# Two fused transformer layers: stack loads issued one step earlier, layer 1's first projections computed inside the second seam

### What is the reference?

```python
x = L0_attn_resid
x = x + _layernorm(_L0_attn_ref(_layernorm(x), Wq, Wk, Wv, Wo))      # 32 heads of 16, 8 kv heads, rope, causal
x = x + _layernorm(_L0_ffn_ref(_layernorm(x), ...))                  # 4-bit weights, silu(gate) * up, inner width 1376
x = x + _layernorm(_L1_attn_ref(_layernorm(x), w_q, w_k, w_v, w_o))  # 32 heads of 128, 8 kv heads, causal
x = x + _layernorm(_L1_ffn_ref(_layernorm(x), ...))                  # base matrix and top 2 of 8 LoRA experts

def _L1_attn_ref(hidden_states, w_q, w_k, w_v, w_o):
    q = (hidden_states @ w_q).reshape(B, S, Hkv, g, D)
    k = (hidden_states @ w_k).reshape(B, S, Hkv, D)
    v = (hidden_states @ w_v).reshape(B, S, Hkv, D)
    scores = jnp.einsum('bqhgd,bkhd->bhgqk', q, k) * scale
    scores = jnp.where(causal, scores, -jnp.inf)
    probs = jax.nn.softmax(scores, axis=-1)
    attn = jnp.einsum('bhgqk,bkhd->bqhgd', probs, v)
    return attn.reshape(B, S, Hq * D) @ w_o
```

### Which lines change?

There are three parts. The stack loads of layer 0's first 512 tokens are issued in step 6, k's and q's together. In the second seam, the weights of layer 1's first head are loaded before the feed-forward's tiles begin and split by GpSimd ahead of its part of the seam; VectorE adds the last four down products in steps 0 to 3 and not in 4 to 7; TensorE makes k, v and the first q of tokens 0 to 511 in pieces of nine products between the transposes of blocks 4 to 7, and those of tokens 512 to 1023 after them. They stand in slot 1 (k), slot 0 (v) and banks 0 and 1 (q) when the attention stage begins. There v comes first, then k and q, v's transposes, the first score block, and only then the second q. GpSimd and not VectorE zeroes the accumulator.

```diff
@@ project_layer0
-                    if s == TB - 1:
+                    if s == TB - 2:
                         load_k(0)
-                    if s == TB:
                         load_q(0)
@@ attention
-    start = [("K", 0), ("VT", 0), ("Q", 0), ("V", 0), ("V", 1), ("Q", 1)] if one else []
-    start += [("S", u, b) for u in range(AHEAD) for b in (3, 2, 1, 0)]
+    start = [("VT", 0), ("K", 0), ("Q", 0)]
+    MADE = len(start)
+    start += [("V", 0), ("V", 1), ("S", 0, 3), ("Q", 1)] + [("S", u, b) for u in range(AHEAD) for b in (3, 2, 1, 0) if (u, b) != (0, 3)]
...
             @block.gpsimd
...
+                pool.memset(acc[:, :, :], 0.0).then_inc(acc_zero, 1)
...
                     for n, (what, j) in enumerate(W_FIRST):
-                        prepare(0, what, j, n + 1, place_start)
+                        if n >= 2:
+                            prepare(0, what, j, n + 1, place_start)
...
             @block.scalar
+                    elif it == ("Q", 0):
+                        act.wait_ge(slot_full, full(g, n))
+                        for h in range(2):
+                            act.activation(qh[:, 0, h * HALF:(h + 1) * HALF], core.banks[h][:, :], ACT.Copy,
+                                           scale=-DH1 ** -0.5).then_inc(q_first_hi, 1)
...
             @block.vector
-                dve.memset(acc[:, :, :], 0.0).then_inc(acc_zero, 1)
-                dve.wait_ge(acc_zero, 1)
...
+                    elif it == ("Q", 0):
+                        dve.wait_ge(q_first_hi, 2)
+                        for h in range(2):
+                            cols = slice(h * HALF, (h + 1) * HALF)
+                            lo = dve.scalar_tensor_tensor(ql[:, 0, cols], core.banks[h][:, :], -DH1 ** -0.5,
+                                                          qh[:, 0, cols].bitcast(F32), ALU.mult, ALU.subtract)
+                        lo.then_inc(slot_free, 1)
...
             @block.tensor
-                pe.sem_inc(slot_full, N)
+                pe.sem_inc(slot_full, N + MADE)
...
-                for it in first:
+                for it in first[MADE:]:
                     item(0, place_start, it)
@@ swiglu
             @block.sync
+                for to, src in ahead:
+                    sp.dma_start(to, src).then_inc(ahead_loaded, 16)
                 turns(sp, body)
                 for b in range(way.RING):
                     way.load(sp, b)
-                for to, src in ahead:
-                    sp.dma_start(to, src).then_inc(ahead_loaded, 16)
...
             @block.gpsimd
                 turns(pool, body)
+                pool.wait_ge(ahead_loaded, 16 * len(ahead))
+                splits = ((projected["wkv_raw"][:, :, :], projected["wkvh"][:, :, :], projected["wkvl"][:, :, :]),
+                          (projected["wq_raw"][:, 0, :, :], projected["wqh"][:, 0, :, :], projected["wql"][:, 0, :, :]))
+                for n, (raw_w, hi, lo) in enumerate(splits):
+                    pool.tensor_copy(hi, raw_w).then_inc(next_hi, 1)
+                    pool.wait_ge(next_hi, n + 1)
+                    pool.tensor_tensor(lo, raw_w, hi.bitcast(F32), ALU.subtract).then_inc(next_lo, 1)
                 for b in range(TB):
                     way.gpsimd(pool, b)
...
             @block.vector
                 for s in range(Seam.STEPS):
-                    if TB // 2 <= s < TB:
-                        add(FT - 1, s)
+                    if s < TB // 2:
+                        add(FT - 1, TB // 2 + s)
                     way.vector(dve, s)
...
             @block.tensor
+                def project(h, what, k0=0, k1=KT):
+
+                    toks = slice(h * HALF, (h + 1) * HALF)
+                    out = {"v": core.slots[0][:, toks], "k": core.slots[1][:, toks], "q": core.banks[h][:, :]}[what]
+                    hi, lo = columns[what]
+                    products(pe, out, [pr for k in range(k0, k1) for pr in three(hi[:, k, :], lo[:, k, :], xh[:, k, toks], xl[:, k, toks])],
+                             k0 == 0, k1 == KT)
+
                 for b in range(TB):
                     way.tensor(pe, b)
+                    if b == 4:
+                        pe.wait_ge(way.lo, 4)
+                        pe.wait_ge(next_lo, 2)
+                        pe.wait_ge(S["added"], ADDED + TB)
+                        project(0, "k", 0, 3)
+                    elif b == 5:
+                        project(0, "k", 3, 4)
+                        project(0, "v", 0, 2)
+                    elif b == 6:
+                        project(0, "v", 2, 4)
+                        project(0, "q", 0, 1)
+                    elif b == 7:
+                        project(0, "q", 1, 4)
+                pe.wait_ge(way.lo, TB)
+                for what in "kvq":
+                    project(1, what)
```

More of the change, by code:

```diff
@@ L883, in attention @@
     place_last = {it: n for n, it in enumerate(schedule(False))}
-    HI0 = sum(it[0] in ("K", "Q", "V") for it in start)
+    HI0 = sum(it[0] in ("K", "Q", "V") and it != ("Q", 0) for it in start)
     with core.stage(name) as sb:
@@ L901, in attention @@
             wq_raw, wkv_raw = io["wq_raw"], io["wkv_raw"]
-            wqh, wql = sb("wqh", [P, 2, KT, P], F32R), sb("wql", [P, 2, KT, P], F32R)
+            wqh, wql, wkvh, wkvl = (io[n] for n in ("wqh", "wql", "wkvh", "wkvl"))
             vt = sb("vt", [P, T])
-            wkvh, wkvl = sb("wkvh", [P, KT, 2 * P], F32R), sb("wkvl", [P, KT, 2 * P], F32R)
         else:
@@ L926, in attention @@
         hi_done = core.sem(f"{name}_hi_done")
+        q_first_hi = core.sem(f"{name}_q_first_hi")
         slot_free = core.sem(f"{name}_slot_free")
@@ L1045, in _ @@
             def _(pool):
-                pool.sem_inc(kv_split, 1)
-                pool.sem_inc(q_split, 2)
+                pool.sem_inc(kv_split, 1 + 1)
+                pool.sem_inc(q_split, 2 + 1)
+                pool.sem_inc(w_hi, 2)
                 pool.sem_inc(wo_split, 2 if one else 1)
+                pool.memset(acc[:, :, :], 0.0).then_inc(acc_zero, 1)
                 def split(raw, hi, lo, count, done):
@@ L1322, in _ @@
                     item(0, place_start, it, his)
-                    his += it[0] in ("K", "Q", "V")
+                    his += it[0] in ("K", "Q", "V") and it != ("Q", 0)
+                dve.wait_ge(acc_zero, 1)
                 for u in range(NORM_AHEAD):
@@ L1759, in _, with swiglu @@
                         select_first(b - 3)
-def swiglu(core, consts, acc, xh, xl, tables, io, x_src, x_dst, ahead):
+def swiglu(core, consts, acc, xh, xl, tables, io, x_src, x_dst, ahead, projected):
     nc = core.nc
@@ L1801, in swiglu @@
         ahead_loaded = core.sem("f0_ahead_loaded")
+        next_hi, next_lo = core.sem("f0_next_hi"), core.sem("f0_next_lo")
         way = Seam(core, "s2", consts, x_src, x_dst, lambda b: acc[:, b, :], lambda eng, b: eng.wait_ge(S["added"], ADDED + b + 1),
@@ L2039, in _ @@
                 down(FT - 1, 0, 1, F_LAST)
+                wkvh, wkvl, wqh, wql = (projected[n] for n in ("wkvh", "wkvl", "wqh", "wql"))
+                columns = {"k": (wkvh[:, :, 0:P], wkvl[:, :, 0:P]), "v": (wkvh[:, :, P:2 * P], wkvl[:, :, P:2 * P]),
+                           "q": (wqh[:, 0, :, :], wql[:, 0, :, :])}
+                def project(h, what, k0=0, k1=KT):
[4 more added lines that the diff above has]
+                             k0 == 0, k1 == KT)
                 for b in range(TB):
                     way.tensor(pe, b)
+                    if b == 4:
[14 more added lines that the diff above has]
+                    project(1, what)
 def mixture_inputs(sb, io):
@@ L2413, in program @@
             wkv_raw = right(nc.sbuf_tensor("wkv_raw", [P, KT, 2 * P], F32, side="right"))
+            wkvh, wkvl = (right(nc.sbuf_tensor(n, [P, KT, 2 * P], F32R, side="right")) for n in ("wkvh", "wkvl"))
+            wqh, wql = (right(nc.sbuf_tensor(n, [P, 2, KT, P], F32R, side="right")) for n in ("wqh", "wql"))
+            projected = {"wkv_raw": wkv_raw, "wq_raw": wq_raw, "wkvh": wkvh, "wkvl": wkvl, "wqh": wqh, "wql": wql}
             ahead = [(wkv_raw[:, :, i * P:(i + 1) * P], io[f"L1_attn_w_{w}"].rearrange("(k p) n -> p k n", p=P)[:, :, 0:P])
@@ L2417, in program @@
                       for j in range(2)]
-            swiglu(core, consts, acc, xh, xl, tables, fed, x_scr[0], x_scr[1], ahead)
+            swiglu(core, consts, acc, xh, xl, tables, fed, x_scr[0], x_scr[1], ahead, projected)
         last = {"at_h": sb("at_h", [P, 2, T], F32R), "at_l": sb("at_l", [P, 2, T], F32R),
@@ L2423, in program @@
                   {"wq": io["L1_attn_w_q"], "wk": io["L1_attn_w_k"], "wv": io["L1_attn_w_v"], "wo": io["L1_attn_w_o"],
-                   "wq_raw": wq_raw, "wkv_raw": wkv_raw, "ahead": loads, **last})
+                   **projected, "ahead": loads, **last})
         ctx_w.close()
```

### Where does the old version spend its time?

How to read it: one execution, slowest core, us unless ns; L and a number is a source line. 1 busy time by engine, 2 the same in 40 slices (tenths; PEclk the granted TensorE clock), 3 DMA queues, 4 the chain that set the end, 5 groups by cost and what they waited for, 6 DMA issues and landing times. The chain is left out here.

```text
span 1802.1 us, 28185 instructions
## 1 busy us (share of the span) xinstructions
PE 1640.6 (91%) x8886; PEld 1300.7 (72%) x8886; DVE 1049.3 (58%) x2356; ACT 804.5 (45%) x1811; POOL 664.7 (37%) x648
## 2 busy tenths in 40 slices
PE   6599999867999847999999999999999999999976
PEld 5455565455888636878888888888888878888755
DVE  5467777285565564545655546646556555555584
ACT  4157777642222234534534444444444444444443
POOL 4313121333333222633532542543533444344352
PEclk9789999988999969999999999999999999999988
DMA  4812110022112030001000000000010000000011
GB/s 140 150 37 39 21 28 12 16 92 80 37 46 66 6 112 30 24 7 30 23 6 29 23 6 29 23 29 6 23 35 6 23 29 6 23 12 13 1 47 47
DMA packets 72543, 63.74 MB, mean 35 GB/s; under 512 B 7203, under 2 KB 54177, under 8 KB 72460
## 3 DMA queue, kind: packets, MB, share of 16 engines
q1 hardware_dynamic: 71134, 60.57, 12.4%
q10 hardware_dynamic: 1344, 2.36, 1.0%
HBM read 50.80 MB, written 11.69 MB: 35 GB/s over the span
## 5 line engine op out<-in xcount | busy, mean ns | idle before, releaser
L1089 POOL TENSOR_TENSOR a_probs<-a_probs,a_rinv 128x128 f32<-128x128 f32 (+7 forms) x256 | 285.9, 1149 | 597.2 <-DVE a_rinv L1281 597.2
L1298 DVE TENSOR_TENSOR a_pt_l<-bank,a_pt_h 128x256 fp32r<-128x256 f32 (+1 forms) x448 | 219.9, 498 | 387.4 <-ACT a_pt_h L1200 381.4
L1200 ACT ACTIVATE a_pt_h<-bank 128x256 fp32r<-128x256 f32 (+1 forms) x448 | 199.3, 445 | 537.3 <-PE bank L1438 535.9
L1242 DVE CUSTOM_DVE_ANT_0 a_probs<-slot,mask 128x1024 f32<-128x1024 f32 (+7 forms) x256 | 191.9, 752 | 57.6 <-PE slot L223 54.3
L737 DVE CUSTOM_DVE_ANT_0 a_junk<-slot,mask 128x128 f32<-128x128 f32 (+7 forms) x256 | 181.3, 753 | 70.0 <-PE slot L761 68.4
L1438 PE MATMUL bank<-ident,a_probs 128*128 128x128 f32 x1152 | 204.3, 277 | 16.2 <-DVE a_pt_l L1298 8.9
L1163 ACT ACTIVATE a_probs<-a_probs,a_low 128x1024 f32<-128x1024 f32 (+7 forms) x256 | 197.7, 777 | 19.2 <-DVE a_low L1242 15.9
L721 ACT ACTIVATE a_pt<-bank 128x512 f32<-128x512 f32 (+3 forms) x384 | 161.5, 498 | 59.2 <-PE bank L788 57.0
L1438 PEld LDWEIGHTS bank<-ident,a_probs 128*128 128x128 f32 x1152 | 142.5, 141 | 56.4 <-DVE a_pt_l L1298 23.5
L223 PE MATMUL bank<-a_pt_h,a_vh 128*128 128x256 f32 (+1 forms) x448 | 177.9, 397 | 0.0
L223 PE MATMUL slot<-a_kh,a_qh 128*128 128x512 f32 (+3 forms) x384 | 133.6, 348 | 12.9 <-DVE a_vt L1254 5.5
(11 more groups left out here) (310 smaller groups left out, 3616.8 us busy)
## 6 DMA issues: line engine op xcount, KB each, us to landing
wq_raw<-in_L_attn_w_q SPq DMA_DIRECT2D x32, 256.0 KB, 5.8
a_wo_raw<-in_L_attn_w_o SPq DMA_DIRECT2D x32, 256.0 KB
f_raw<-in_L_ffn_qweight_gu SPq DMA_DIRECT2D x80, 64.0 KB, 2.2
a_q_stack<-q_parts SPq DMA_DIRECT2D x30, 128.0 KB
f_raw<-in_L_ffn_qweight_down SPq DMA_DIRECT2D x10, 256.0 KB, 3.3
acc<-in_L_attn_resid SPq DMA_DIRECT2D x8, 256.0 KB, 4.9
q_parts<-p_rh SPq DMA_DIRECT2D x8, 256.0 KB, 2.6
q_parts<-p_rl SPq DMA_DIRECT2D x8, 256.0 KB, 2.9
```

Source lines behind the costliest of these rows:

```text
L1089: pool.tensor_tensor(block_of(u, b), block_of(u, b), rinv[:, u % NB, b:b + 1].to_broadcast([P, width(u, b)]), ALU.mult).then_inc(norm_done, 1)
L1200: act.activation(pt_h[:, n % 4, c:HALF], tbank[n % 2][:, c:HALF], ACT.Copy).then_inc(pt_hi, 1)
L1242: dve.tensor_tensor_reduce(block_of(u, b), slot_of(n)[:, 0:w], mask[:, T - w:T], 1.0, 3e38, ALU.add, ALU.min, low[:, i, b:b + 1]).then_inc ...
L1298: dve.tensor_tensor(pt_l[:, n % 4, c:HALF], tbank[n % 2][:, c:HALF], pt_h[:, n % 4, c:HALF].bitcast(F32), ALU.subtract).then_inc(pt_lo, 1)
```

### How long did it take before?

| | |
|---|---|
| time, median of 3 runs | 1801.38 us (1800.14 to 1803.76) |
| profiled execution | 1803.83 us, span 1802.1 us |
| mean granted TensorE clock | 0.962 |
| TensorE busy | 1640.6 us (91%) |
| VectorE busy | 1049.3 us (58%) |
| ScalarE busy | 804.5 us (45%) |
| GpSimd busy | 664.7 us (37%) |

### What did the forecast say?

Around the second seam the kernel was taken to be bound by a serial chain, not a full engine. The seam's 7.5 us and layer 0's 2 us sum to 9.5 us: 1801.4 - 9.5 = 1792 us, range 1786 to 1798.

### What happened to the run time?

The edit hardly moved the run time (-0.48%).

The changed kernel takes 1792.32 us (median of 5, 1791.86 to 1795.14), the kernel before 1800.14 us in the same session (5 runs, 1799.56 to 1803.76): ratio 0.9952, 95% interval 0.9941 to 0.9963, so 8.6 us less by the ratio (6.6 to 10.6).

The account below looks back on a forecast made before the run.

Parts of the forecast that it names:

- Where the products begin: Second seam: the 72 products can begin when four blocks of x are split, about 649 us.
- The clock: Second seam: nine products at half clock, 0.43 us each, then full clock at 0.23 us each, 63 products in 15 us.
- The way to a slower kernel: Second seam: never full clock between transposes, 72 products take 31 us instead of 18, kernel 1805 us; chance of slower 0.05.
- The end of the products: Second seam: the three projections of layer 1 end near 670 us, 11 us earlier.
- What is given back: After the second seam: stage change and taking v, k and q exposed before v's transposes and first scores, 3 to 4 us.
- The gain at the first normalisation: Layer 1's attention: the first normalisation, at 700.94 us before, comes 7 to 8 us earlier.
- Layer 0: Layer 0: first half's stack loads go out about 4.5 us earlier, into room on the DMA engines; 2 us gained.
- The zeroing of the accumulator: Start of layer 1's attention: VectorE's zeroing leaves nothing on the path; no time counted for it.
- seam term: Second seam: 7.5 us of the forecast gain, from the first normalisation coming 7 to 8 us earlier.

### Why was the prediction right?

The forecast was 1792 us with a range of 1786 to 1798, and 1792.3 us was measured. The main cause of the gain is the one that it named: TensorE makes 36 of the 72 products of k, v and the first q of layer 1 while the other engines are still busy with the last blocks of the second seam. With these 36 made after the last block instead, and all else as changed, the kernel took 1802.25 us, no less than the kernel before (ratio 1.0002, 0.9991 to 1.0012), the first normalisation of layer 1's attention came 8.4 us later than in the changed kernel, and v's transposes for its second kv head 9.6 us later. (Times "after the additions" below are counted from VectorE's last pair of additions in the feed-forward's tile loop, which stand at 622.27 us in the trace before.)

- **Where the products begin.** Forecast: when four blocks are split, about 649 us on the old kernel's clock. Measured: 26.69 us after the feed-forward's last pair of additions, which is 649.0 us there (622.27 + 26.69).
- **The clock.** Forecast: nine products at 0.43 us, then full clock. Measured: nine 0.43 us apart from 645.53 on, and 0.23 us from 650.39 on, with transposes between. The way to a slower kernel that the prediction gave (half clock through the seam) did not come. What it did not foresee is that half clock came back behind the seam: the first score products, at 671.67 us, are 0.43 us apart again.
- **The end of the products.** Forecast 11 us earlier; measured 12.1 us (46.67 against 58.80 us after the additions). That is net of something that the prediction did not price: the seam itself became 2.6 us longer (its last low part is done 37.92 and not 35.37 us after the additions), 0.8 us of it also with all products behind the last block (36.17).
- **What is given back.** Forecast 3 to 4 us for the stage change and for taking v, k and q. Measured 4.8 us: from the 72nd product to the first normalisation it is 24.7 us and was 19.9 us. To v's first transposes it is 3.9 us more than before (4.1 and 0.2), as forecast; from there it is 0.9 us more (20.6 and 19.6), although the new order of scores and second q saves 1.4 us, and TensorE's granted clock over the whole stretch was 0.86 where it had been 1.00. What that clock cost by itself was not tried. The gain at the first normalisation is 78.67 - 71.35 = 7.3 us; 7 to 8 were forecast.
- **Behind the first normalisation.** The forecast stopped there. By v's transposes for the second kv head ("the second head" below) the gain is 8.6 us (195.63 against 204.21 us after the additions): in the 12 us behind TensorE's wait for the first normalised block the granted clock was 0.88, and 0.77 before the change. These 1.2 us were not forecast, and why the clock differs was not tried; they are luck.
- **Layer 0.** Forecast: 2 us from the stack loads issued in step 6. Alone they gave 2.9 us (1.1 to 4.9). The forecast lies inside that interval; the term was perhaps somewhat small. By the traces (six with the early loads, two without) 1.5 us come at the wait for the first q, and 1.3 us more in the attention behind it, where TensorE's granted clock in 84 to 100 us was 0.69 to 0.73 with the early loads and 0.61 to 0.65 without. In the one trace with the early loads alone only 0.3 of the 1.3 us appears, so that part is not shown to be theirs.

Two more steps failed or were left out.

- **The loads of layer 1's weights.** The prediction did not price their move. Although they stand in the seam's part of the code, the queue had issued them at 560 us, 60 us before the seam, and they gained nothing by going first; ahead of the packed weights they hold the sync queue for 2.1 us, and the feed-forward starts 2.2 us later (10.9 against 8.6 us from the stage's start to the first unpacking, four traces each). Over the whole feed-forward it is 2.6 us (211.0 against 208.4 us). The changed kernel with these loads put back took 1791.0 us (1788.84 to 1792.53); that time alone does not prove the cost, the traces show it.
- **The zeroing of the accumulator.** The prediction said that VectorE's zeroing leaves nothing on the path. True of the old kernel, where TensorE was then still making k. In the new order VectorE's copy of v and low part of k are what TensorE waits for, and with the zeroing on VectorE that wait was 8.12 us and not 3.73; the normalisation came 3.95 us later, the second head 5.1 us later, and the kernel took 1800.04 us (ratio 0.9985, where the changed kernel has 0.9952). The move to GpSimd is thus a needed part of the gain.

The sum by what was measured: 8.6 us at the second head, 2.9 in layer 0, less 2.6 for the loads, is 8.9 us, against 8.6 us (6.6 to 10.6) by the ratio. The forecast 9.5 us was near in part by luck: its seam term (7.5) was 1.1 us small, its term for layer 0 (2) perhaps 0.9 us small, and the loads' cost of 2.6 us was missing; these errors partly cancel.

The other explanation of the gain, that the wait for the weights' split was the loss, falls: with the split moved into the seam and nothing else, the kernel took 1801.15 us (ratio 0.9992, 0.9981 to 1.0003). One VectorE instruction beside the split then took 1.5 us longer, the seam became 2.1 us longer, and the normalisation came 0.9 us later. The new order in the attention is the smaller part: with the second q made ahead of all score blocks, as before the change, the first normalisation came 1.4 us later than in the changed kernel and the second head 2.6 us later, and the kernel took 1796.64 us (ratio 0.9968).

### What carries over to other kernels?

Where an engine waits through a chain of small steps, give it work in pieces that need only the part already done, sized so that the chain's own work for that engine is not held up for long; the same work put right behind the chain, even without a stage change between, can gain nothing. When work moves, look again at what stood beside it: an instruction that was hidden (the 3.5 us zeroing) is on the path once its neighbour is gone, and loads that already land in time only do harm further ahead in the queue. Measure the parts by stretches of the trace, since here whole executions of the same code scatter by some 4 us to either side while the stretches of the seam repeat to half a microsecond or better, and follow them until the kernels run alike again: at the first normalisation the gain was 7.3 us, at the second head 8.6.

### What did the runs show of the hardware?

- VectorE's y, with both inputs in SBUF, took 2.26 us and not 0.75 us while GpSimd subtracted from SBUF, and ended 0.56 us after it.
- Issuing four loads took 2.1 us of the sync queue, and that showed in full at an engine that waited for the load issued behind them.
- In the attention that follows the stack loads the granted clock differed from execution to execution. In 84 to 100 us it was 0.61 and 0.65 without the early loads and 0.69 to 0.73 with them. In 100 to 120 us it was 0.74 in both traces without them, and with them 0.74 (these loads alone), 0.83 (four traces) and 1.00 (the changed kernel). Its cause was not tried.
- Behind the same wait of 5.44 us TensorE's products were 0.43 us apart for about 3 us in the changed kernel and for about 5 us in the kernel before. Over 12 us that is a granted clock of 0.88 and of 0.77, and 1.2 us of time. With one trace of each kernel the cause stays open.
